# Four-head score tiles in three attentions, recurrence kept channels first, x added on TensorE

## What was changed

Layer 1: queries and keys of four heads are used as 32-row tiles at rows 0, 32, 64 and 96, one bank for each head with both query tiles in it; the mask factor is applied in PSUM, and one VectorE instruction adds the mask term and takes the minimum (scores are negated). GpSimd no longer touches the scores; it does both halves of the weight splits for layer 2. Context has 256 columns for four heads at a time. The reciprocal is taken of 8 columns and spread by GpSimd and TensorE. The first eight key parts for layer 2 use unsplit float32; the bias rows are one matmul. Layer 0's readout and group norm stay channels first. x is added by an identity matmul into the accumulating bank, and ScalarE writes x back beside the statistics. Layer 3 has the same row tiles, its sums come from the exponential's accumulator, and its MLP input comes out of the previous MLP transposed.

```diff
@@ layer 1 attention
-                for j in range(HALF * p, HALF * (p + 1)):
-                    m = pe.matmul(ps[:, p, (j % HALF) * T:(j % HALF + 1) * T], qz[:, HPG * g + j, q * P:(q + 1) * P],
-                                  kb[:, head_rows(HPG * g + j)[0], :], start=True, stop=True)
+                for q in range(TC):
+                    for j in heads:
+                        r = tile_rows(j)
+                        m = pe.matmul(ps[:, j, q * T:(q + 1) * T], qp[g % 2][r, g // 2, q * P:(q + 1) * P], kb[r, g // 2, :],
+                                      start=True, stop=True)
...
-                    for j in range(HALF * p, HALF * (p + 1)):
-                        m = pe.matmul(ps[HP * j:HP * (j + 1), 6, q * P:(q + 1) * P], vb[:, kc, HPG * g + j, :],
-                                      pT[i % 2][:, kc, j, :], start=(kc == 0), stop=(kc == 1))
+                    for j in range(HPG):
+                        m = pe.matmul(ps[tile_rows(j), OUT_BANK, 0:T], vb[:, kc, head_of(g, j), :], pT[HPG * (g % 2) + j][:, kc, :],
+                                      start=(kc == 0), stop=(kc == 1))
...
-                    v.scalar_tensor_tensor(out=sc[i % SC][:, h, :], in0=two(ps[:, p, :]), scalar=HD ** -0.5,
-                                           in1=mask[:, i % 2:i % 2 + 1].broadcast_to([P, HALF, T]), op0=ALU.mult, op1=ALU.mult)\
+                bank = two(ps[:, j, :])
+                v.scalar_tensor_tensor(out=bank, in0=bank, scalar=-(HD ** -0.5), in1=mask, op0=ALU.mult, op1=ALU.mult)\
...
-                v.tensor_reduce(nmx[i % SC], sc[i % SC], AX.X, ALU.max, negate=True).then_inc(S("at_nmx"), 1)
+                for q in range(TC):
+                    m = v.tensor_tensor_reduce(out=sc[n % SC][:, q, :], in0=ps[:, j, q * T:(q + 1) * T], in1=mask_sub[:, q, :],
+                                               scale=1.0, scalar=3.0e38, op0=ALU.add, op1=ALU.min,
+                                               accum_out=nmx[(n0 + g) % 3][:, TC * j + q:TC * j + q + 1])
...
-                v.reciprocal(rin[g % 2], ps[:, 2, 0:T]).then_inc(S("at_rin"), 1)
+                v.reciprocal(rin[g % 2], ps[:, OUT_BANK, T:T + TC * HPG]).then_inc(S("at_rin"), 1)
@@ parts for layer 2
-                pe.matmul(o, plus_minus[r, :], w_hi[r, rows], start=False, stop=False)
-                m = pe.matmul(o, plus_minus[r, :], w_lo[r, rows], start=False, stop=True)
+                m = pe.matmul(o, sign, v_rows[:, 0:2 * D2], start=False, stop=True)
...
+            if j < SLICES:
+                pe.wait_ge(S(f"slot_k{j % SLOTS}"), 16 * (j // SLOTS + 1))
+                w = slot[0][j % SLOTS].rearrange("p (k n) -> p k n", k=EC)
+                return pe_channels_in(pe, bank, lambda k, e: w[:, k, e * P:(e + 1) * P], lambda k: ctxT[:, k, :])
@@ layer 0 readout
-                for c in range(TC):
-                    for n in range(S0):
-                        at = ((c * EC + e) * S0 + n) * HC
-                        m = pe.matmul(bank[:, at:at + HC], st[:, e, n, c * P:(c + 1) * P], head_sum, start=True, stop=True)
+            def read_out(e):
+                pe.wait_ge(*turns.emptied("bonus"))
+                bank = turns.open(pe, f"y{e}")
+                pe.matmul(bank[:, 0:T], centre[:, S0, :], bv[:, e, :], start=True, stop=False)
+                for n in range(S0):
+                    pe.wait_ge(S("read"), S0 // 2 * e + n // 2 + 1)
+                    m = pe.matmul(bank[:, 0:T], centre[:, n, :], st[:, e, n, 0:T], start=False, stop=(n == S0 - 1))
@@ layer 0 VectorE
+            for n in range(S0):
+                scan(0, n)
+            bank = turns.wait_full(v, "bonus")
+            turns.done(v.tensor_tensor(bv, two(bank), rkvw["v"], ALU.mult), "bonus")
+            for n in range(S0 // 2, S0):
+                outer(n)
+            for i in range(S0 // 2):
+                read(0, i)
...
+            for i in range(S0 // 2):
+                read(1, i)
+                for n in range(2 * i + 3, min(2 * i + 5, S0)):
+                    scan(1, n)
+            centred_gate(0)
+            centred_gate(1)
@@ x added on TensorE, in each attention output and each MLP
+            for c in range(TC):
+                pe.matmul(banks[c][:, 0:E], ident[:, :], x[:, c, :], start=True, stop=False)
+            for k in range(NG):
+                pe.wait_ge(S("at_c"), NG * a + k + 1)
...
+        def act_rows_out(s, tag, norm):
+            for c in range(TC):
+                bank = turns.wait_full(s, f"{tag}{c}")
+                s.wait_ge(S("ln_stat"), TC * LN[norm] + c + 1)
+                turns.done(s.activation(x[:, c, :], bank[:, 0:E], ACT.Copy), f"{tag}{c}")
@@ layer 3
-                for j in range(HALF * p, HALF * (p + 1)):
-                    m = pe.matmul(ps[:, j, :], qz3[:, HPG * g + j, :], k3[:, g, :], start=True, stop=True)
+                for j in range(HPG):
+                    r = slice(HP * j, HP * (j + 1))
+                    m = pe.matmul(ps[:, j, :], q3[r, g, :], k3[r, g, :], start=True, stop=True)
...
-                v.reciprocal(ri3[g % 2], ps[:, 7, 0:P]).then_inc(S("r_ri"), 1)
+                v.reciprocal(inv3[g % 2], sum3[g % 2]).then_inc(S("r_inv"), 1)
...
+            pe.matmul(bank[:, 0:E], ident[:, :], y, start=True, stop=False)
             for k in range(NG):
-                m = pe.matmul(bank[:, 0:E], ctx3[:, k, :], ow_pad[:, k, :], start=(k == 0), stop=(k == NG - 1))
+                if k == NG - 1:
+                    context(k)
+                pe.wait_ge(S("r_c"), k + 1)
+                m = pe.matmul(bank[:, 0:E], ctx3[:, k, :], ow_pad[:, k, :], start=False, stop=(k == NG - 1))
```

More of the change, by code:

```diff
@@ L543, in dve_split @@
[L543 to L555, removed]
-            m.then_inc(S("kv_lo"), 1)
@@ L674, in pe_layer0 @@
+            pe.wait_ge(S("spread_in"), 16)
+            pe.wait_ge(*turns.emptied("v"))
+            for n in range(S0 // 2):
+                spread(n)
+            pe.wait_ge(S("centre_in"), 16)
             pe.wait_ge(S("ruk"), EC)
             bank = turns.open(pe, "bonus")
-            for c in range(TC):
-                for e in range(EC):
+            for e in range(EC):
+                m = pe.matmul(bank[:, e * T:(e + 1) * T], centre[:, S0 + 1, :], ruk[:, e, :], start=True, stop=True)
@@ L678, in pe_layer0 @@
+            turns.close(m)
+            for n in range(S0 // 2, S0):
+                spread(n)
+            project("g", 4, W0.index('Wg'))
+            read_out(0)
+            pe.wait_ge(S("ctx_hi"), 1)
+            pe.wait_ge(S("ctx_lo"), 1)
+            pe_fill(pe, 'y')
+            read_out(1)
+            bank = turns.open(pe, "var")
+            for e in range(EC):
+                pe.wait_ge(S("sq"), e + 1)
+                for c in range(TC):
                     at = c * H0 + e * HC
-                    m = pe.matmul(bank[:, at:at + HC], ruk[:, e, c * P:(c + 1) * P], head_sum, start=True, stop=True)
+                    m = pe.matmul(bank[:, at:at + HC], sq[:, e, c * P:(c + 1) * P], head_mean, start=True, stop=True)
@@ L1037, in pe_attention @@
-            for p in range(2):
-                context(STEPS - 1, p)
-            slice_part(STEPS - 1 if a == 0 else STEPS - 2)
-            spread(NG - 1)
+            slice_part(1)
+            scores(1, range(HPG // 2))
+            transposes(0, 0)
+            transposes(0, 1)
+            scores(1, range(HPG // 2, HPG))
+            transposes(0, 2)
+            slice_part(2)
+            transposes(0, 3)
+            slice_part(3)
+            scores(2)
+            for g in range(1, NG):
+                transposes(g, 0)
+                transposes(g, 1)
+                context(g - 1)
+                transposes(g, 2)
+                sums(g - 1)
+                transposes(g, 3)
+                if g + 2 < NG:
+                    scores(g + 2)
+                spread(g - 1)
+                slice_part(3 + g)
@@ L1348, in pe_heads @@
             queries(2)
-            keep_awake(pe, 6, 5)
+            pe.wait_ge(S("x_biased"), 4 + a)
+            for c in range(TC):
+                pe.matmul(ps[:, 7, c * E:(c + 1) * E], ident[:, :], x[:, c, :], start=(c == 0), stop=False, skip_group_check=True)
+            keep_awake(pe, 6, 3)
             for h in range(H2):
@@ new lines, in query_part, with key_part3 @@
+            def query_part(k):
+                pe.wait_ge(S("own_t"), k + 1)
+                for g in range(NG):
+                    m = pe.matmul(queries[:, g * P:(g + 1) * P], qw_pad[:, k, g * P:(g + 1) * P], ownT[:, k, :],
+                                  start=(k == 0 and g == 0), stop=(k == EC - 1), skip_group_check=True)
+                return m
+            def key_part3(k, g):
+                return pe.matmul(keys[g // 2][:, (g % 2) * T:(g % 2 + 1) * T], kw_pad[:, k, g * P:(g + 1) * P], xT[:, k, :],
+                                 start=(k == 0 and g % 2 == 0), stop=(k == EC - 1), skip_group_check=True)
@@ L1671, in spread @@
             def spread(g):
```

(42 more changed lines are left out.)

1150 lines of the change are left out of this document (587 added, 563 removed).

## The computation

```python
# layer 0: RWKV block. 32 heads of 8, decay w per channel, initial state from ctx
xn = layernorm(x); sx = shift(xn) - xn
r, k, v, g, w = projections of xn + sx * (maa + mix)        # 5 low-rank mixes
for t in range(256):                                        # per head
    a_t = r_t @ (diag(u) k_t v_t^T + S);  S = k_t v_t^T + diag(w_t) S
x += (group_norm_per_head(a) * silu(g)) @ Wo.T              # then a squared-relu channel mix
# layer 1: 16 heads of 16, self-attention, cross-attention to ctx, MLP 1024
scores = q @ k.T / 4;  scores = scores * mask - 10000 * (1 - mask)
x += softmax(scores) @ v @ w_o + b_o                        # twice; then gelu MLP
# layer 2: two cross-attentions, 16 heads of 128, one extra bias key; MLP 1024
# layer 3: 16 heads of 16, keys = ctx (masked) and x, 512 in all; rmsnorm; MLP 1024
```

## Where the time went without the edit

| | before |
|---|---|
| time, median of 3 runs (lowest to highest) | 492.61 us (491.91 to 493.99) |
| span of the profiled execution, slowest core | 490.6 us (all cores 487.7 to 490.6) |
| TensorE matmul busy | 444.2 us, 91% |
| VectorE / ScalarE / GpSimd busy | 248.5 / 212.1 / 211.1 us |
| chain of waits, by engine | TensorE 73%, VectorE 17%, GpSimd 3% |
| layer 1's first projection starts (chain) | 106.8 us |
| output projection of self-attention, of cross-attention | 171.9 us, 236.7 us |
| layer 2's MLP starts | 410.6 us |
| layer 3's first projection starts | 427.8 us |

### Its profile

The page is one execution under the profiler, slowest core; times in us unless marked ns, Lnnn a source line. Parts: engine busy times, 40 slices in busy tenths (PEclk is TensorE's granted clock), DMA queues, the critical chain, the costliest instruction groups (busy, mean ns, idle before and its releaser), DMA issues.

```text
span 490.6 us, 7140 instructions; the slowest of 8 cores (487.7 to 490.6 us)
## 1 busy us (share of the span) xinstructions
PE 444.2 (91%) x2652; PEld 361.0 (74%) x2652; DVE 248.5 (51%) x462; ACT 212.1 (43%) x494; POOL 211.1 (43%) x217
## 2 busy tenths in 40 slices
PE   4899499999799987999999999979999999899986
PEld 3588488787677765777777798867798878665665
DVE  3359472347856559665503456543555642155340
ACT  2224023644756325656223556533465533146513
POOL 3806534584864137763204366545377543100000
PEclk9898557999999999999999999999999999999999
DMA  7940009214111100300566800008000000000000
GB/s 191 322 121 24 20 8 293 88 43 151 44 43 44 65 1 1 130 1 1 178 209 223 291 2 1 1 0 279 2 2 1 0 1 2 0 0 1 2 0 12
DMA packets 6942, 34.32 MB, mean 70 GB/s; under 512 B 790, under 2 KB 2040, under 8 KB 4856
## 3 DMA queue, kind: packets, MB, share of 16 engines
q1 hardware_dynamic: 6908, 33.86, 21.3%
HBM read 33.72 MB, written 0.13 MB: 69 GB/s over the span
## 4 chain that ended last, share of the span: by engine, by line
PE 73%; DVE 17%; POOL 3%; issue 3%; ACT 2%; DMA 1%; SPq 1%; POOLq 0%; ACTq 0%; DVEq 0%
PE ps L1326 6%; PE ps L384 6%; PE ps L393 5%; PE ps L1306 5%; PE ps L585 5%; PE ps L1335 5%; PE ps L570 4%; PE ps L973 4%; PE ps L1288 4%; PE ps L996 3%; DVE z_a L823 3%; PE ps L983 3%; PE ps L1317 3%; PE ps L361 2%; PE ps L586 2%
## 5 line engine op out<-in xcount | busy, mean ns | idle before, releaser
L555 POOL TENSOR_TENSOR w_lo<-z_s,w_hi 128x512 fp32r<-128x512 f32 (+1 forms) x40 | 50.3, 1269 | 43.0 <-ACT w_hi L541 24.4
L1492 POOL TENSOR_TENSOR z_a<-z_a,z_w 128x512 f32<-128x512 f32 x32 | 33.2, 1041 | 49.9 <-DVE z_w L1435 48.8
L1181 POOL TENSOR_TENSOR z_a<-z_a 128x512 f32<-128x512 f32 x32 | 40.2, 1276 | 24.4 <-DVE z_a L1124 24.3
L973 PE MATMUL ps<-z_a 128*128 128x256 f32 x128 | 33.5, 393 | 7.2 <-DVE z_a L1124 7.2
L1373 ACT ACTIVATE z_a<-ps,z_w 128x257 f32<-128x257 f32 x64 | 29.9, 472 | 20.3 <-DVE z_w L1427 20.3
L1326 PE MATMUL ps<-z_a,kv_zone 128*128 128x256 f32 x128 | 34.6, 392 | 1.8 <-DVE w_lo L1447 1.6
L1074 ACT ACTIVATE z_a<-z_a 128x256 f32<-128x256 f32 x64 | 27.3, 498 | 17.5 <-DVE z_a L1130 17.5
L1382 ACT ACTIVATE z_a<-ps 128x512 f32<-128x512 f32 x32 | 19.1, 597 | 34.5 <-PE ps L1317 34.5
L1306 PE MATMUL ps<-kv_zone,z_w 128*128 128x257 f32 x128 | 33.2, 382 | 0.2
L1445 DVE TENSOR_SCALAR w_hi<-ps,cols 128x256 fp32r<-128x256 f32 x32 | 15.5, 484 | 35.1 <-PE ps L1335 34.6
L973 PEld LDWEIGHTS ps<-z_a 128*128 128x128 f32 x128 | 22.3, 189 | 13.9 <-DVE z_a L1124 5.3
(11 more groups left out here) (239 smaller groups left out, 1126.0 us busy)
## 6 DMA issues: line engine op xcount, KB each, us to landing
z_s<-wkv_dram SPq DMA_DIRECT2D x16, 512.0 KB, 4.2
z_a<-w_dram SPq DMA_DIRECT2D x2, 1024.0 KB, 13.2
z_w<-w_dram SPq DMA_DIRECT2D x2, 1024.0 KB, 7.5
z_s<-wq_dram SPq DMA_DIRECT2D x1, 2048.0 KB, 9.4
z_a<-wo_dram SPq DMA_DIRECT2D x1, 2048.0 KB, 14.8
z_a<-wq_dram SPq DMA_DIRECT2D x1, 2048.0 KB, 9.5
z_w<-wo_dram SPq DMA_DIRECT2D x1, 2048.0 KB, 17.6
z_a<-fc_dram SPq DMA_DIRECT2D x2, 1024.0 KB, 20.4
```

The source lines that it names most:

```text
L555: m = g.tensor_tensor(w_lo[r, c], src, w_hi[r, c].bitcast(F32), ALU.subtract)
L973: m = pe.matmul(ps[:, p, (j % HALF) * T:(j % HALF + 1) * T], qz[:, HPG * g + j, q * P:(q + 1) * P], kb[:, head_rows(HPG * g + j)[0], :], s ...
L1181: g.tensor_tensor(part, part, wide(mask_add[:, i % 2, :], 1, [P, HALF, T]), ALU.add).then_inc(S("at_add"), 1)
L1492: g.tensor_tensor(part, part, wide(small["inv"][h % 2], 2, [P, TC, T]), ALU.mult).then_inc(S("l2_norm"), 1)
```

## Forecast, written ahead of the run

The prediction took TensorE, busy for 91% of the span and 73% of the chain, to bound most stages. Its terms, 30 + 9 + 10 + 3.5, about 53 us, gave 440 us, range 422 to 458 us.

## Timing with the edit

Faster: a run takes 14.2% less time than it did.

| | before | after |
|---|---|---|
| time, median | 492.71 us (5 runs) | 422.58 us (5 runs) |
| ratio to before | | 0.8576 [0.8556, 0.8595] |
| span of the profiled execution | 490.6 us | 420.6 us |
| TensorE / VectorE / ScalarE / GpSimd busy | 444.2 / 248.5 / 212.1 / 211.1 us | 381.7 / 196.7 / 202.2 / 149.9 us |

The kernel before was run again beside the new one, hence 492.71 us here. The change saves 70.1 us; 53 were forecast.

What follows compares the result with a forecast made beforehand.

Steps and rivals of the forecast that it cites:

- the recurrence: Layer 0's scans, readout and group norm: overlapping the 7.0 us readout with the scans and shortening the norm saves about 9 us.
- the last attention: Layer 3: scores from 15.0 us to 5 to 6, and less work in the tail, together saving about 10 us.
- the two attentions of layer 1: The two 16-head attentions: about 30 us saved from both, with part of the bias saving in it.
- scores on 32-row tiles: Attention score matmuls: tiles on different rows overlap, so 128 records need 13 us instead of 33.5, saving 21.
- context: Attention context matmuls: four tiles at once, half as many records at 256 columns, 10 us instead of 19.0, saving 9.
- bias rows: Attentions: second bias row matmul goes, first (13.0 us) becomes one short full-height pass; 10 us saved, about 7 on the path.
- VectorE as a near rival: Attentions: VectorE's score passes and fused add-and-minimum take 26 us per attention plus ends, below the roughly 50 us each took.
- The slower case: Attentions: VectorE passes with scores in PSUM at both ends cost twice as much; kernel 500 us; chance of slower 0.03.
- less if the clock still falls: Recurrence: the saving of about 9 us would be smaller if the clock still falls; no size given.
- idle stretch: Second readout, at 56.3 us: its 7.0 us were said to run at a lowered clock after TensorE had been idle.
- x added on TensorE and finer waits: Five norms, some 0.4 us each, so 2 us; finer waits in the feed-forward parts 1 to 2; 3.5 together.

## Review

### Why the prediction was right on the attentions and short on the rest

The forecast was 440 us, 422 to 458, faster; measured were 422.6 us (ratio 0.8576 [0.8556, 0.8595]), 0.6 us inside the lower end of the range. The direction and the main mechanism held; the recurrence and the last attention were mis-sized, both too low, and the width of the range covered that only just.

**Main cause: less TensorE time in the two attentions of layer 1.** The prediction took TensorE as the limit and had scores on 32-row tiles fall from 33.5 to 13 us, context from 19.0 to 10. They fell to 11.4 and 8.6. In the two attentions TensorE's busy time went from 101.2 to 74.4 us and the elapsed time from 109.1 to 82.5, with TensorE idle for 7.9 us before and 8.2 after. With full-height scores and context in short blocks put back in layer 1, and all else of the change kept, the kernel took 447.1 us. These two parts of the change therefore hold some 24 of the 70 us, the largest part that any run isolated. Between cores that kept the full clock, the two attentions took 109.1 us before, 104.5 in that run and 81.1 in the new kernel. About 30 us were forecast for the stage, with the start, tail and bias rows in it; 31.9 came. The bias rows' busy time fell by 13.3 us in the whole kernel (13.0 and 9.3 to 9.0), where 10 were forecast; how much of it was on the path was not tested.

The Trainium skill, "TensorE: Matmul & The Clock Gate", section "Part 3: Packing small matmuls — row/col tiling", gives 3.07 times for four row tiles of height 32 and 512 columns. This trace agrees: 15.0 to 4.6 us is 3.3 times at 512 columns, and 33.5 to 11.4 is 2.9 times at 256.

**Context was right in size, but not by the reason of the wider columns.** The prediction had it cheaper because four tiles run at once with half as many records. Of the same 256 records of 128 columns, two heads at a time, a run with the blocks back to back needed 8.8 us, and one with them in four short blocks between transposes 17.5. What counts is that the tiles on different columns follow each other without other matmuls between. The context's place, not its width, made the difference of 12.3 us between these two runs (447.1 against 434.8), of which 8.7 are the records' own and 2.8 the transposes next to them.

**VectorE as a near rival.** The prediction put VectorE at 26 us per attention. It was busy for 23.7 and 23.0 of 42.4 and 40.1 us and held the scores up for 2.1 us in all. Its relief may still have been needed: before, it was busy for 38.8 us in the first attention, which now takes 42.4 in all. No run has the tiles with VectorE's old load. The slower case, that passes from PSUM to PSUM cost twice as much, fell: one took 695 ns, a pass to SBUF 687. The fused add and minimum took 419 ns plus 84 ns to read the accumulator, 1.0 us a head, as assumed (0.96).

**The recurrence was the term most mis-sized: 9 us forecast, 18.7 measured.** The prediction counted the 7.0 us second readout, overlapped, and a shorter norm. The distance from the start of the spread (the matmuls ahead of the scans) to the output projection, 51.0 us before and 32.3 after, splits in three.

First, the second readout begins 5.8 us sooner (22.4 us after the spread, not 28.2). Two scans had taken 1.75 and 3.40 us instead of 0.72 while GpSimd worked; the kernel before with GpSimd idle there began this readout 4.8 us sooner and took 4.4 us less. The prediction missed these waits, though the trace of before held them. Second, the readout takes 3.5 us and not 7.0; in the kernel before with wide matmuls put among the narrow ones it took 4.0 us at a clock of 0.99, so 3.0 of the 3.5 are the clock. Third, from the readout's end to the output projection it took 15.7 us at a granted clock of 0.50 and takes 6.4 at 1.00. The kernel before prices the clock in this by itself: on three of its cores the clock came back some 9 us earlier, and the same work took 12.6 us. So at least 3.2 of the 9.3 us are the clock, and up to 6.1 the shorter norm and the work around it; these two were not separated further.

The prediction named the lowered clock at the readout, and not that it lasted through everything behind it, on the slowest core up to 80.3 us. Nor does the new kernel escape it: its first readout ran at the low level on six of eight cores, which cost 1.5 us up to the output projection. The prediction had allowed for that ("less if the clock still falls").

The Trainium skill, "SBUF — State Buffer", section "Terms", says that VectorE and GpSimd share a port pair held for a whole instruction, while the other is fully blocked. The trace agrees in kind: with GpSimd idle beside them, no scan took over 748 ns.

**The prediction put the fall of the clock down to an idle stretch.** For the second readout of the kernel before this is not so. TensorE idled from 49.9 to 56.3 us, but the clock had fallen earlier: it was 0.55 between 46 and 48 us, with TensorE busy for the full 2.00 us with matmuls of 16 columns, though a wait of 1.0 us stood ahead of them. With 24 such matmuls added to the new kernel it fell with TensorE busy in all of each 2 us window, from 44 us on. So a row of narrow matmuls went before the fall in both. Idle time is not ruled out elsewhere: in the first readout of the new kernel the clock fell behind a wait of 2.29 us, on six of eight cores that all had this wait.

**The last attention: 10 us forecast, 15.6 measured.** The scores fell from 15.0 to 4.6 us as forecast (5 to 6). With full-height scores put back, in layer 1 and in the last attention, the last stage was 9.7 us longer: the tiles alone are worth what the prediction gave to the whole stage. The other 5.9 us are the rest of the change there. Up to the first exponential the stage took 10.4 us and takes 7.6; from there to the last context 32.2 and 25.4; behind it 20.2 and 14.1. The prediction counted transposes of x, the late reciprocal and most of the output projection, and overlooked that the padded queries go with the tiles: 16 small VectorE copies with 5.5 us of busy time, 4 of them ahead of the first scores and 12 between the first maxima, where they stood on the chain of waits for 4.1 us. What these parts are worth by themselves was not tested.

**x added on TensorE and finer waits: 3.5 us forecast, 2.9 measured** from layer 1's MLP to the end of layer 2's. This was not tested by a run.

The stages sum to 70 us: 19.7 + 31.9 + 2.9 + 15.6. The forecast missed by 17 us: some 10 in layer 0, 5.6 in layer 3 and 1.9 in layer 1's attentions.

### What to carry to other kernels

Where TensorE is the limit, look for matmuls that carry zeros in their rows or fill 32 columns of the array, and place four such tiles directly behind one another: the mean of one record says nothing of it, the busy time of the group does. Before a forecast, look at the longest instruction of a group beside its median, and at the granted clock of everything behind a dip and not of the dip alone. Look at all cores of one execution: where the clock comes back earlier on some, the difference is its price, with no further run (12.6 against 15.8 us here).

### What was not expected of the hardware

The granted clock fell to the lower level in rows of 16-column matmuls with TensorE busy for 2.00 of 2.00 us. This is seen in the kernel before from 46 us on and, with no wait ahead of it, in the new kernel with 24 of them added, where 256-column matmuls that followed took 6.1 us for what takes 3.5. One wide matmul per four or eight narrow ones did not hold it: with one per eight in the first half the whole kernel took the same time (0.9997 [0.9977, 1.0016]), with one per four it took 497.2 us, as the clock fell first and 13 fillers, mostly at the low level, took 8.3 us. Nor is the clock the same from core to core: behind the same wait of 2.29 us it fell on six cores of the new kernel and not on two.

Equal matmuls on 32-column tiles took 8.8 us in one block and 17.5 us in four short blocks, and the 128 transposes next to the short blocks grew from 18.4 to 21.2 us.

VectorE's scan of 128x255, 0.72 us as a rule, took up to 3.40 us beside GpSimd, and in a median over 16 this did not show.
